# Turning softmax probabilities on TensorE instead of by DMA, with the layernorms and x loads of an attention and experts kernel moved

### What does this kernel compute?

```python
xn = layernorm(x)                                  # over C = 1024, no scale or shift
x  = x + attention(xn) + experts(xn)

# attention: only every 4th token of a segment of 2048 (512 tokens), 16 heads of 64, causal
q, k, v = split(xi @ w_in.T + b_in)
o = softmax(mask(q @ k.T / 8)) @ v
out[every 4th token] = o @ w_out.T + b_out         # 0 for all other tokens

# experts: 2 shared and 8 routed blocks of 128 hidden columns; the best 6 of 8 count
shared = (silu(xn @ ws1) * (xn @ ws2)) @ ws3
w = top6(softmax(xn @ wr)), normalised
routed = sum_e w[e] * ((silu(xn @ w1[e]) * (xn @ w2[e])) @ w3[e])
```

### What does the change do?

- The probabilities are turned by TensorE: a new step `pt` does 2(j + 1) transposes of 128x128 for score step j into one bank of PSUM; VectorE copies the first three of a head pair into PT, ScalarE the fourth. The exponential now waits for TensorE to have read its buffer of Pb. The order within a head pair changes, and `av` moves up.
- Tiles 8 to 11 (group 2) are turned by TensorE too, with the `xt` step that groups 0 and 1 had.
- In the plain groups the layernorms of the next group begin among the downs and end after the third expert, where they ended after the sixth; in attention their two halves are pulled apart.
- The loads of x from tile 8 on are issued by GpSimd, not by SyncE; tiles 4 to 7 wait for the first shared weight. The addition of epsilon moves from GpSimd to VectorE. The first units and the loads of weights are reordered.

```diff
...
     u = 2 * (hp - 4)
     yield ("score", seg, hp, 0)
     yield ("score", seg, hp, 1)
-    yield ("down", m, 0) if early else ("ug", g, u)
+    if hp >= 1:
+        yield ("pt", seg, hp - 1, 3)
+    if early:
+        yield ("down", m, 0)
+    else:
+        yield ("ug", g, u)
     yield ("pnorm", seg, hp, 0)
+    if hp >= 1:
+        yield ("av", seg, hp - 1)
+    yield ("pt", seg, hp, 0)
     yield ("score", seg, hp, 2)
     if early:
         if hp >= 1:
...
         yield ("uu", g, u)
         if hp == 4:
             yield ("v", seg, 1, 3)
+    yield ("pnorm", seg, hp, 1)
     if hp < 7:
         yield ("q", seg, hp + 1)
-    yield ("pnorm", seg, hp, 1)
+    yield ("pt", seg, hp, 1)
     yield ("score", seg, hp, 3)
     if hp < 7:
         yield ("k", seg, hp + 1)
+    yield ("pnorm", seg, hp, 2)
+    if not early:
+        yield ("ug", g, u + 1)
+    yield ("pt", seg, hp, 2)
     if early:
-        yield ("pnorm", seg, hp, 2)
+        if seg == 0:
+            yield ("ln_stat", 4 * (g + 1) + hp)
         yield ("down", m, 1)
     else:
-        yield ("ug", g, u + 1)
-        yield ("pnorm", seg, hp, 2)
         yield ("ua", g, u + 1)
         yield ("uu", g, u + 1)
     yield ("pnorm", seg, hp, 3)
-    if not early:
+    if early:
+        if seg == 0:
+            yield ("ln_norm", 4 * (g + 1) + hp)
+    else:
         yield ("hg", g, hp - 4)
-    if hp >= 1:
-        yield ("av", seg, hp - 1)
-    if early and seg == 0:
-        yield from ln(4 * (g + 1) + hp)
 
 
 def attention(seg, g):
...
     yield ("gb", g)
     for hp in range(8):
         yield from head_pair(seg, hp, g)
+    yield ("pt", seg, 7, 3)
 
 
 def plain_group(g):
...
         yield ("att_off",)
     if g == 2:
         yield ("w", "wo")
-    for m in range(0 if g == 2 else 4 * (g - 1), 4 * g):
+    first = 0 if g == 2 else 4 * (g - 1)
+    yield ("ln_stat", 4 * (g + 1))
+    for m in range(first, 4 * g):
         yield from down(m)
-        if m == 4 * (g - 1):
+        if m == first:
+            yield ("ln_norm", 4 * (g + 1))
             yield ("gb", g)
+        if m == first + 2:
+            yield from ln(4 * (g + 1) + 1)
     if g == 6:
         yield ("w", "att1")
     for e in range(E):
         yield from unit(g, e)
-        if e in (0, 2, 3, 5):
-            yield from ln(4 * (g + 1) + (0, 2, 3, 5).index(e))
+        if e in (0, 2):
+            yield from ln(4 * (g + 1) + 2 + e // 2)
         if e % 2 == 1:
             yield ("hg", g, e // 2)
 
 
 def first_groups():
-    yield ("w", "s0")
+    yield ("w", "s")
     yield ("ln_stat", 0)
     for n in range(4):
         if n < 3:
             yield ("ln_stat", n + 1)
         yield ("ln_norm", n)
         yield ("xt", n)
-        if n == 1:
-            yield ("w", "e01")
+    yield ("w", "e01")
     yield ("router", 0)
-    yield ("ug", 0, "s0")
+    yield from unit(0, "s0")
     yield ("ln_stat", 4)
-    yield ("uu", 0, "s0")
+    yield ("ug", 0, "s1")
     yield ("ln_stat", 5)
     yield ("ln_norm", 4)
+    yield ("uu", 0, "s1")
     yield ("xt", 4)
     yield ("w", "e23")
-    yield ("ug", 0, "s1")
     yield ("ln_stat", 6)
     yield ("ln_norm", 5)
     yield ("xt", 5)
-    yield ("uu", 0, "s1")
     yield ("ln_stat", 7)
     yield ("ln_norm", 6)
     yield ("xt", 6)
...
     yield ("rank", 0)
     yield from unit(1, "s1")
     yield ("gate", 0)
+    yield ("w", "w3")
     for e in range(E):
         for g in range(2):
             yield from unit(g, e)
...
             if (g, e) == (1, 0):
                 yield ("gate", 1)
                 yield ("gb", 1)
-            if (g, e) == (0, 1):
-                yield ("xl", 8)
-                yield ("xl", 9)
-                yield ("w", "w3")
             if e in (4, 5):
-                yield from ln(8 + 2 * (e - 4) + g)
+                n = 8 + 2 * (e - 4) + g
+                yield ("ln_stat", n)
+                yield ("ln_norm", n)
+            if e in (5, 6):
+                yield ("xt", 8 + 2 * (e - 5) + g)
             if e % 2 == 1:
                 yield ("hg", g, e // 2)
     yield ("w", "att0")
...
             ring = 8
         elif st == "score":
             at[step] = 4 + 2 * (step[3] % 2)
-        elif st in ("ug", "uu", "xt", "router", "down", "q", "k", "v", "av"):
+        elif st in ("ug", "uu", "xt", "router", "down", "q", "k", "v", "av", "pt"):
             at[step] = k % ring
             k += 1
     return at
...
             @block.sync
             def _(sy):
                 for n in range(8):
+                    if n == 4:
+                        sy.wait_ge(d_sh[0], 16)
                     sy.dma_start(out=xf(n), in_=x_of(n)).then_inc(d_x0[n], 16)
 
-                def load_x(n):
-                    sy.dma_start(out=xf(n), in_=x_of(n)).then_inc(d_x[n % 2], 16)
-
                 for st, *at in steps():
-                    if st == "xl":
-                        (n,) = at
-                        sy.wait_ge(v_xn, n - 7)
-                        sy.wait_ge(p_uu, U_NO[(0, 0)] + 1)
-                        load_x(n)
-                    elif st == "ln_norm":
+                    if st == "ln_norm":
                         (n,) = at
                         g = n // 4
-                        if g < 2:
+                        if n < NPE:
                             continue
                         sy.wait_ge(v_xn, n + 1)
                         if g in XN_BEFORE:
...
                         t = n % 4
                         sy.dma_start_transpose(out=xn_of(g)[:, :, P * t:P * (t + 1)],
                                                in_=xn_tm[:, n % 2, :]).then_inc(d_xt[n % 2], 16)
-                        if n + 2 < NTILE:
-                            load_x(n + 2)
                     elif st == "gate":
                         (g,) = at
                         sy.wait_ge(v_gt, g + 1)
...
                             out=g_of(g).rearrange("p e t -> p (e t)"),
                             in_=dgate[g].rearrange("e j t -> (e j t)")[None, :].broadcast_to(
                                 [P, E * 512])).then_inc(d_g[g % 2], 16)
-                    elif st == "pnorm":
-                        seg, hp, j = at
-                        n = 8 * seg + hp
-                        i = 4 * n + j
-                        sy.wait_ge(v_pn, i + 1)
-                        if n == 0:
-                            sy.wait_ge(p_dn, 16)
-                        elif n >= 2:
-                            sy.wait_ge(p_av, n - 1)
-                        nb = 2 * (j + 1)
-                        b0 = 0 if j < 2 else 4
-                        sy.dma_start_transpose(
-                            out=PT[:, n % 2, b0:b0 + nb, 128 * (j % 2):128 * (j % 2) + 128],
-                            in_=Pb[:, i % NPB, 0:j + 1, :, :].rearrange("p c h k -> p (c h k)")).then_inc(
-                                d_p[i % NPB], 16)
                 for i in range(NRES):
                     sy.wait_ge(d_out[i], 16 * len(range(i, NTILE, NRES)))
                 sy.nop()
...
                     gp.dma_start(out=Wv[:].rearrange("p (a b) k -> p a b k", a=4),
                                  in_=dwv[i % 2].rearrange("a p b k -> p a b k")).then_inc(d_wv, 16)
 
+                def load_x(n):
+                    gp.dma_start(out=xf(n), in_=x_of(n)).then_inc(d_x[n % 2], 16)
+
                 def load_res(m):
                     if m >= NRES:
                         gp.wait_ge(d_out[m % NRES], 16 * (m // NRES))
...
                     if st == "ln_stat":
                         (n,) = at
                         c = n % 4
-                        gp.wait_ge(v_mv, n + 1)
-                        gp.tensor_scalar(out=ve[:, c:c + 1], in0=mv[:, c, 1:2], scalar1=float(EPS), scalar2=None,
-                                         op0=ALU.add).then_inc(g_ve, 1)
-                        gp.wait_ge(g_ve, n + 1)
+                        gp.wait_ge(v_ve, n + 1)
                         if n == 0:
                             gp.wait_ge(g_const, 4)
                         if n >= 4:
                             gp.wait_ge(v_xn, n - 3)
                         gp.tensor_tensor(out=rs[:, c:c + 1], in0=ve[:, c:c + 1], in1=mhalf[:],
                                          op=ALU.pow).then_inc(g_rs, 1)
+                    elif st == "ln_norm":
+                        (n,) = at
+                        if 8 <= n and n + 2 < NTILE:
+                            gp.wait_ge(v_xn, n + 1)
+                            load_x(n + 2)
                     elif st == "w":
                         (what,) = at
-                        if what == "s0":
+                        if what == "s":
                             load_wsh(0)
                             gp.dma_start(out=Wr[:], in_=dwr).then_inc(d_wr, 16)
                             load_wsh(1)
...
                         elif what == "e47":
                             for e in range(4, 8):
                                 load_wgu(e)
+                            gp.wait_ge(v_xn, 2)
```

(66 more changed lines are left out.)

### What does the profiler show before the change?

How to read it: one execution, slowest core, us unless ns; L and a number is a source line. 1 busy time by engine, 2 the same in 40 slices (tenths; PEclk the granted TensorE clock), 3 DMA queues, 4 the chain that set the end, 5 groups by cost and what they waited for, 6 DMA issues and landing times.

```text
span 729.6 us, 10391 instructions; the slowest of 8 cores (707.8 to 729.6 us)
## 1 busy us (share of the span) xinstructions
PE 604.4 (83%) x3200; PEld 272.3 (37%) x3200; DVE 317.2 (43%) x689; ACT 170.3 (23%) x420; POOL 108.9 (15%) x184
## 2 busy tenths in 40 slices
PE   1669992999879587799999989989939489999695
PEld 1334441444333233344444434444414134444342
DVE  4434362323634355456613543642353335656311
ACT  1221110000114225355300100100103334455200
POOL 5230021012101111210022102102000001210021
PEclk9989996999979799899999999999969779999898
DMA  8899759988826999742144718628921998742132
GB/s 200 161 127 180 204 129 194 177 250 186 172 47 121 193 129 212 166 77 51 38 147 142 131 48 270 144 52 250 195 67 31 176 93 181 166 78 51 37 87 86
DMA packets 95765, 99.39 MB, mean 136 GB/s; under 512 B 71120, under 2 KB 71264, under 8 KB 94688
## 3 DMA queue, kind: packets, MB, share of 16 engines
q0 software_dynamic: 21088, 56.71, 36.4%
q1 hardware_dynamic: 74624, 42.02, 29.2%
HBM read 87.70 MB, written 16.84 MB: 143 GB/s over the span
## 4 chain that ended last, share of the span: by engine, by line
PE 44%; DMA 27%; DVE 11%; issue 8%; ACT 3%; POOL 3%; SPq 2%; DVEq 1%; POOLq 0%; ACTq 0%
PE PS L667 17%; PE PS L689 11%; DMA PT<-Pb 7%; PE PS L709 6%; DMA XF<-x 5%; DMA XN<-xn_tm 4%; PE PS L696 4%; DMA res<-x 3%; PE PS L721 3%; DVE bns L774 3%; DMA out<-res 3%; ACT Pb L960 2%; DMA gates<-gateT 2%; DVE xn_tm L788 2%; POOL rs L556 2%
## 5 line engine op out<-in xcount | busy, mean ns | idle before, releaser
L667 PE MATMUL PS<-XN,Wgu 128*128 128x512 bf16 x896 | 201.3, 381 | 1.8 <-DVE HT L857 1.6
L667 PEld LDWEIGHTS PS<-XN,Wgu 128*128 128x128 bf16 x896 | 87.2, 98 | 104.7 <-issue 4.4
L689 PE MATMUL PS<-W,HT 128*128 128x512 bf16 x448 | 112.8, 397 | 0.0
L926 ACT ACTIVATE sil<-PS 128x512 bf16<-128x512 f32 x64 | 38.1, 597 | 315.4 <-PE PS L667 245.1
L874 DVE TENSOR_TENSOR res<-PS,res 128x512 f32<-128x512 f32 x64 | 43.1, 687 | 132.6 <-PE PS L696 52.3
L960 ACT ACTIVATE Pb<-PS,nmx 128x128 bf16<-128x128 f32 (+3 forms) x128 | 66.1, 525 | 110.5 <-DMA PT<-Pb 61.4
L689 PEld LDWEIGHTS PS<-W,HT 128*128 128x128 bf16 x448 | 45.1, 102 | 55.4 <-issue 8.0
L886 DVE TENSOR_REDUCE nmx<-PS 128x2 f32<-128x256 f32 (+1 forms) x64 | 51.5, 821 | 25.8 <-PE PS L740 24.7
L709 PE MATMUL PS<-XN,Wqk 128*128 128x512 bf16 x256 | 61.2, 384 | 0.0
L667 PE MATMUL PS<-XN,Wsh 128*128 128x512 bf16 x224 | 57.4, 419 | 0.5 <-DVE sil L840 0.5
L608 POOL DMA_DIRECT2D out<-res x32 | 17.9, 560 | 248.1 <-DVE res L874 241.1
(11 more groups left out here) (86 smaller groups left out, 534.0 us busy)
## 6 DMA issues: line engine op xcount, KB each, us to landing
res<-x POOLq DMA_DIRECT2D x32, 512.0 KB, 7.0
out<-res POOLq DMA_DIRECT2D x32, 512.0 KB, 4.8
XF<-x SPq DMA_DIRECT2D x26, 512.0 KB, 5.1
Wqk<-wqk POOLq DMA_DIRECT2D x16, 512.0 KB, 7.2
G<-gates SPq DMA_DIRECT2D x7, 1024.0 KB, 10.1
Wgu<-wgu POOLq DMA_DIRECT2D x8, 512.0 KB, 11.6
Wv<-wv POOLq DMA_DIRECT2D x4, 1024.0 KB, 16.3
W<-w POOLq DMA_DIRECT2D x1, 2560.0 KB, 34.9
```

Of the source, the lines that this page charges most:

```text
L667: ins = t_.matmul(PS[:, b, :], w[:, ci, c0:c0 + P], xn[:, ci, :], start=(ci == 0), stop=(ci == CI - 1))
L689: ins = t_.matmul(PS[:, b, :], h_of(g, u)[:, P * t:P * (t + 1)], W3[:, k, cols], start=(k == 0), stop=(k == 9 and not attended))
L926: s.activation(out=sil[:, i % NSIL, :], in_=PS[:, BANK[step], :], func=AF.Silu).then_inc(a_sil, 1)
```

### How long did it take before?

| stretch, us | what runs | PE busy, us | granted clock | DMA share | GB/s |
|---|---|---|---|---|---|
| 0 to 30 | first layernorms, group 0 | 10.03 | 1.00 | 0.93 | 198 |
| 30 to 60 | group 1 begins | 22.00 | 0.83 | 0.87 | 127 |
| 90 to 150 | experts of 0 and 1, group 2 begins | 46.63 | 0.89 | 0.86 | 166 |
| 150 to 182 | downs, experts of group 2 | 31.78 | 1.00 | 0.84 | 218 |
| 182 to 213 | change to group 3 | 22.07 | 0.83 | 0.65 | 134 |
| 213 to 270 | attention of group 3, first part | 43.67 | 0.91 | 0.77 | 131 |
| 270 to 347 | attention of group 3, second part | 66.46 | 0.93 | 0.68 | 128 |
| 347 to 400 | group 4 | 52.47 | 1.00 | 0.39 | 113 |
| 520 to 560 | change to group 7 | 27.97 | 0.83 | 0.37 | 77 |
| 560 to 600 | attention of group 7, first part | 27.68 | 0.79 | 1.02 | 132 |
| 600 to 680 | attention of group 7, second part | 75.25 | 1.00 | 0.56 | 114 |
| 680 to 730 | last downs | 34.86 | 0.89 | 0.25 | 73 |

### What was expected?

TensorE was taken as the bound, busy 604.4 of the 729.6 us span. The terms gave 726.5 - 35 - 34 + 19.4 - 7 - 3 = 667, stated as 672 us since other cores had less to gain, range 655 to 694.

### Did it help?

The kernel now needs 2.2% more time.

The changed kernel takes 745.30 us, the median of 4 runs; the kernel before took 727.06 us beside it. The ratio is 1.0219, with a 95% interval of 1.0121 to 1.0316: slower by 2.2%. The profiled execution took 741.08 us, with a span of 739.5 us on the slowest core and 721.9 to 739.5 us on the eight.

The account below looks back on a forecast made before the run.

Parts of the forecast that it names:

- the change takes the DMA out of that loop: Attention: scores wait for Ks behind an exponential held by a DMA turn of Pb; about 35 of 46.3 us go.
- The other way: Attention: 64 in-order turns on TensorE each wait 1.3 us behind the softmax chain, adding 83 us; about 750 us, slower 0.03.
- The price of the transposes: TensorE: 16 x 20 transposes in attention and 32 for group 2, 55 ns each; 352 cost 19.4 us.
- about 34 of the 39.3 us go as well: Five group changes: router waits for XN turned by DMA shrink through earlier layernorms and group 2 turned by TensorE.
- the reordered start: Start of the kernel: its reordering gives back 3 us.
- The 7 us for the clock: Stages with waits, granted clock 0.79 to 0.93 against 1.00 elsewhere: an estimated 7 us comes back.

### Why was the prediction wrong?

The prediction was 672 us (655 to 694), faster with a chance of 0.94; the kernel got 2.2% slower, 745.3 us against 727.1 us.

**The main cause.** TensorE now turns the probabilities itself, in order, and the places that its turns were given leave too little other work between a score and the turn that needs its softmax. On the slowest core it waits 38.0 us for VectorE's scaling of the probabilities and 16.3 us for ScalarE's copy of the fourth turn of a head pair, and spends about 21 us on the transposes; the two attention stretches (first to last score of groups 3 and 7) went from 120.7 and 110.6 us to 130.9 and 126.5 us. With the turning by DMA put back and the rest of the change kept, the kernel took 716.9 us. With all 320 transposes left on TensorE and only the order changed (fourth scaling ahead of the last products on VectorE, matmuls with Vs and first turn later, product with the gates later) it took 699.9 us, 4.2% under the kernel before. So the order turned this change into a loss, not the move to TensorE as such.

**The step that failed: "the change takes the DMA out of that loop, so I expect about 35 of the 46.3 us of attention's waits to go".** The old waits did go, but new ones of 54.3 us took their place: the waits rose by 8 us where 35 were to go. I took the old ones off without asking what TensorE would wait for instead. Before, the scaling and the turn ended in a matmul with Vs almost a pair later, and nothing on TensorE stood directly behind the scaling of the running pair. After, four steps a pair do. VectorE's order, from which it could have been read, was in the diff: the fourth scaling stands behind the product of a unit that, in a late pair, TensorE ends 0.9 us before it wants the turn (326.05 us, and 328.11 less the wait of 1.17 us). Of the 38.0 us, 22.5 stand before the fourth turn. With that scaling alone moved ahead of the product 0.3 us were left there, but the matmuls with Vs then waited 35.9 us for the copy in place of 16.3.

**The other way was named, and its 750 us came close partly by luck.** The prediction had 64 turns at 1.3 us each, 83 us, as its way to the other side, with a chance of 0.03 for a slower kernel. The mechanism was the right one and that chance far too low. But the waits for the scaling came to 38.0 us, 0.6 us a turn, and those for the copy, which that sentence didn't have, to 16.3 us; 750 us also counted gains outside attention that didn't come (below).

**The price of the transposes was nearly right.** I took 55 ns each, 17.6 us for the 320 in attention. Eight take 0.44 us after the change as before it, and the four turns of a pair, 0.22, 0.32, 0.33 and 0.44 us to the start of the next matmul, come to 1.3 us, or 21 us for 16 pairs. The Trainium skill's page "TensorE: Matmul & The Clock Gate" (Part 1) gives 55.6 ns from start to start for 128 columns at 2.4 GHz, and the trace's eight, 0.44 / 8 = 55 ns each, agree.

**The second step that failed: "about 34 of the 39.3 us go as well".** The routers' wait for XN fell from 39.3 to 7.1 us, as forecast, but its worth didn't come. Everything besides the turning gained 9 to 10 us (716.9 us against 726.8 us) where the prediction had counted 34 for the routers, 7 for the clock and 3 for the start: about 34 of the 78 us between its sum of 667 us and 745.3 us; attention is the rest. From the router of group 4 to that of group 7 it gained: 190.0 us became 180.9 us. From the router of group 2 to that of group 3 the time grew from 73.9 to 79.1 us, though the wait of 8.9 us that ended it on the slowest core was gone: TensorE now waits there behind res, the rows of x that the downs are added to (12.7 us on the slowest core). With the 2 MB of Wo loaded behind the downs those waits fell to 4.6 us, but the router of group 3 waited 9.5 us and the kernel took 749.5 us. The DMA engines are busy in most of that stretch, so a layernorm that starts earlier seems only to change which transfer TensorE waits for; that this limits the stretch is argued, not shown. The Trainium skill ("Trainium Kernel Development and Optimization", Key Constraints) says that DMAs issued from several queues share the same 16 engines. The run with Wo moved agrees: Wo is issued by GpSimd and the turns of XN by SyncE, and the two turns that were then issued beside Wo landed after 18.1 us (median), where the last two of the changed kernel took 6.2 us. A run that moves the loads of x alone wasn't made, so their part stays open.

**The start and the clock.** I had put 3 us on the reordered start; TensorE's waits for the first layernorms were 25.0 us and are 24.4 us, so nothing can be seen of it. The 7 us for the clock were of the right sign: the granted clock of the slowest core rose from 0.934 to 0.965. No run separates what that gave back.

### What carries over to other kernels?

Before a step is moved from a DMA onto an engine that works in order, write down for each new wait what that engine does between the producer and the new step, and compare it with the chain in between. Here one unit of 1.7 us stood against a chain of about 2.9 us (in a late pair of the fastest kernel the first score ends at 301.2 us and its scaling at 304.1 us); a unit more there, with three other steps reordered, turned a loss of 2.2% into a gain of 4.2%. Where several such waits stand in one loop, taking one away hands most of it to the next: moving the fourth scaling alone gained nothing that the ratio shows, moving the matmuls with Vs alone about 5 us, which the intervals don't bear out, both together 17 us, and all four reorderings 46 us. And a wait that was taken off a stretch in which the DMA engines are busy nearly all along came back here as a wait for another transfer.

### What was not expected of the hardware?

In the run that moved only the scaling of the fourth score step forward, TensorE waited less for scaling and copy over both attention groups (48.9 us against 54.3 us), but the stretch of group 3 got longer, 139.0 us against 130.9 us. In that stretch alone the waits rose, on the slowest cores from 17.2 us for the scaling and 8.0 us for the copy to 6.3 and 22.1 us, 3.2 us in all. The rest goes with the clock. The waits had been gathered into fewer, longer ones, and the clock fell behind some of them. The timeline of that run shows one:

```profile
240.60 0.59 PE L693 MATMUL PS<-W,HS 128*128 128x512 bf16 x2
244.22 0.74 PE L772 MATMUL PS<-PT,Vs 128*64 128x256 bf16 x12 [3.02 <-ACT PT L1001]
...
245.70 3.33 PE L725 MATMUL PS<-Wv,XN 128*128 128x512 bf16 x8
248.87 1.89 PE L713 MATMUL PS<-XN,Wqk 128*128 128x512 bf16 x8
```

Shortly after an idle time of 3.02 us, eight matmuls of 512 columns take 3.17 us to the start of the next group, where eight take 1.72 us a little later: nearly all at the lower level, 1.2 GHz, against 2.4 GHz. The mean granted clock by stretch (us, PE busy, PEld, DVE, ACT, POOL, then the clock, the DMA share and GB/s), with the fourth scaling earlier and then in the changed kernel:

```profile
264.00:304.00 40.00, 30.02 (x181) 14.27 (x181) 22.28 (x51) 16.11 (x43) 8.21 (x11) 0.88 0.58 125
304.00:334.00 30.00, 26.84 (x155) 12.61 (x155) 15.57 (x36) 13.36 (x34) 0.72 (x1) 0.90 0.23 50
```

```profile
264.00:304.00 40.00, 32.61 (x205) 15.57 (x207) 24.63 (x55) 17.36 (x45) 8.73 (x11) 0.96 0.57 129
304.00:334.00 30.00, 24.41 (x166) 11.96 (x168) 16.77 (x42) 14.78 (x39) 0.72 (x1) 1.00 0.12 18
```

The cores of that one run show that the clock, and not the waits, makes this part of the difference: on the slowest core and on core 3 TensorE waits the same 22.1 and 6.3 us in group 3, but with a mean granted clock of 0.93 the stretch takes 139.7 us and with 0.96 it takes 134.1 us. So the wait of 3 us above cost about 1.5 us again behind it, while on core 3 fewer of the same waits were followed by a fall of the clock. The many waits of under 2 us in the changed kernel mostly weren't: its clock is 1.00 in six of the seven attention stretches that were read, and the seventh holds its one longer wait, of 3.3 us, with the clock's fall behind it. The sum of the waits alone doesn't say what they cost.
